# Unread TensorE products put into three idle stretches of a convolution and attention network

### Which function is being tuned?

```python
x = x + _L0_conv_ref(_gn(x), ...)      # kernels made from each image's mean
x = x + _L1_conv_ref(_gn(x))           # 3x3 box sums of each channel
t = _to_tokens(x)                      # 4096 tokens of 128 channels
t = t + _L2_attn_ref(_ln_t(t), ...)    # softmax attention, 8 heads
t = t + _L2_ffn_ref(_ln_t(t), ...)     # 8 experts, 2 chosen for each token
t = t + _L3_attn_ref(_ln_t(t), ...)    # linear attention
t = t + _L3_ffn_ref(_ln_t(t), ...)     # 8 wider experts

def _gn(v): ...                        # (v - mean) / sqrt(var + eps) in groups of 4 channels
def _L3_attn_ref(x, Wq, Wkv):
    Q, K = elu(q) + 1, elu(k) + 1
    KV = einsum('nshd,nshv->nhdv', K, v / N)
    Z = 1 / (einsum('nlhd,nhd->nlh', Q, K.sum(axis=1)) + EPS)
    return einsum('nlhd,nhdv,nlh->nlhv', Q, KV, Z) * N
```

### What does the change do?

It adds calls of `keep_warm` at seven places: three products around the group statistics of the box stage, four in the first image of softmax attention, five at the start of linear attention and one behind its first transpose. Where `top.X` is given, the products read `X` instead of `T`. Nothing else is changed.

```diff
@@ box_conv, tensor
             nc.tensor.matmul(MEAN, gavg[:], mean_c[:], start=True, stop=True).then_inc(mean_ps, 1)
+            keep_warm(nc, top, 1, 7)
             pe.wait_ge(var_ready, 1)
             nc.tensor.matmul(VAR, gavg[:], sq[:], start=True, stop=True).then_inc(var_ps, 1)
+            keep_warm(nc, top, 2, 7)
             pe.sem_inc(tok_ps, 4)
@@ softmax_attention, tensor
             project_v(0, 0)
+            keep_warm(nc, top, 2, 6, top.X)
             transpose(1, 1)
             two_maxima(0, 0, 0)
+            keep_warm(nc, top, 1, 6, top.X)
             two_maxima(0, 0, 2)
             project_q(1, 1, True)
             project_k(1, 1)
...
             two_maxima(0, 0, 4)
+            keep_warm(nc, top, 1, 6, top.X)
@@ linear_attention, tensor
         def _(pe):
+            keep_warm(nc, top, 5, 7, top.X)
             pe.wait_ge(w_in, 2 * 16)
@@ linear_attention, tensor, transpose
                 ins.then_inc(xT_ps, 1)
+                if first:
+                    keep_warm(nc, top, 1, 7, top.X)
```

### What does the profiler show before the change?

One profiled execution on the slowest core, in us unless ns is written; L12 is line 12 of the kernel. 1 busy time (PEld: TensorE's weight loads), 2 busy tenths in 40 slices (PEclk: granted clock), 3 DMA queues, 4 the chain that ended last, 5 costly groups with the idle time before them and its releaser, 6 DMA issues. The chain is left out here.

```text
span 816.8 us, 17562 instructions
## 1 busy us (share of the span) xinstructions
PE 674.4 (83%) x4961; PEld 520.3 (64%) x4961; DVE 530.7 (65%) x1717; ACT 437.7 (54%) x1167; POOL 393.5 (48%) x455
## 2 busy tenths in 40 slices
PE   3797877988888872689999376783899999999996
PEld 1454755666666651357888255662788888888882
DVE  7654865799999985377777479978633333433334
ACT  2241544788888861365555377758454444444435
POOL 5500424378888865056666400010267676776740
PEclk9898896999999995799999779985599999999999
DMA  6100000011111113363332322004011111111108
GB/s 216 56 2 19 8 1 1 14 41 55 53 45 50 50 58 92 94 185 107 87 90 79 102 65 65 2 19 189 11 42 45 46 47 44 49 45 46 49 23 308
DMA packets 45431, 53.16 MB, mean 65 GB/s; under 512 B 9235, under 2 KB 33179, under 8 KB 45088
## 3 DMA queue, kind: packets, MB, share of 16 engines
q1 hardware_dynamic: 36480, 34.68, 14.2%
q0 software_dynamic: 8864, 17.39, 7.0%
HBM read 30.33 MB, written 18.43 MB: 60 GB/s over the span
## 5 line engine op out<-in xcount | busy, mean ns | idle before, releaser
L2357 DVE TENSOR_TENSOR f_h<-ps,f_silu 128x512 f32<-128x512 f32 x71 | 49.1, 692 | 121.5 <-ACT f_silu L2308 121.5
L2194 POOL DMA_INDIRECT d_results<-d_y,d_xg x71 | 71.1, 1001 | 65.0 <-DVE d_y L2363 35.2
L2308 ACT ACTIVATE f_silu<-ps 128x512 f32<-128x512 f32 x71 | 42.4, 597 | 108.9 <-PE ps L2247 108.8
L2187 POOL DMA_INDIRECT f_xg<-f_normed,f_gather x71 | 69.0, 972 | 56.7 <-POOLq L1855 33.4
L2194 POOL DMA_INDIRECT f_results<-f_y,f_scatter x71 | 72.0, 1015 | 46.0 <-issue 32.3
L1158 DVE TENSOR_REDUCE negmax<-ps 128x2 f32<-128x512 f32 x128 | 82.4, 686 | 12.3 <-PE ps L985 10.8
L881 ACT ACTIVATE X<-ps 128x512 f32<-128x512 f32 x128 | 69.7, 601 | 27.7 <-PE ps L1004 27.7
L2268 PE MATMUL ps<-f_w_out,f_hT 128*128 x568 | 75.2, 276 | 0.6 <-DVE f_y L2363 0.6
L1790 POOL DMA_INDIRECT d_rows<-d_row_buffers,d_slot x64 | 62.7, 979 | 24.2 <-issue 14.6
L2268 PEld LDWEIGHTS ps<-f_w_out,f_hT 128*128 128x128 f32 x568 | 69.0, 192 | 0.9 <-issue 0.9
L2247 PE MATMUL ps<-f_w_high,f_x_high 128*128 x142 | 50.9, 440 | 0.0
(11 more groups left out here) (368 smaller groups left out, 1909.3 us busy)
## 6 DMA issues: line engine op xcount, KB each, us to landing
d_xg<-d_rows SPq DMA_DIRECT2D x71, 66.0 KB
d_row_buffers<-T SPq DMA_DIRECT2D x32, 128.0 KB, 2.4
f_raw<-in_f_in SPq DMA_DIRECT2D x16, 256.0 KB, 2.9
e_yg<-d_results SPq DMA_DIRECT2D x16, 256.0 KB, 2.7
f_ys<-f_results SPq DMA_DIRECT2D x8, 512.0 KB, 6.5
X<-in_x SPq DMA_DIRECT2D x4, 512.0 KB, 5.3
d_raw<-in_d_in SPq DMA_DIRECT2D x8, 256.0 KB, 2.9
f_w_out<-in_f_out SPq DMA_DIRECT2D x1, 2048.0 KB, 7.6
```

What stands on the lines that cost most here:

```text
L2187: nc.gpsimd.indirect_dma_start(xg[:, n % 4, :], None, moe.xn_dram, bass.IndirectOffsetOnAxis(ap=moe.gather[:, n:n + 1], axis=0)).then_inc( ...
L2194: nc.gpsimd.indirect_dma_start(moe.y_dram, bass.IndirectOffsetOnAxis(ap=at, axis=0), y[:, n % RING, :], None, bounds_check=TOK * moe.TOP - ...
L2308: nc.scalar.activation(silu[:, n % 2, :], GATE(n), ACT.Silu).then_inc(silu_ready, 1)
L2357: nc.vector.tensor_tensor(h[:, n % 2, :], UP(n), silu[:, n % 2, :], ALU.mult).then_inc(h_ready, 1)
```

### How fast was the old version?

| what | value |
|---|---|
| time, median of 3 runs (lowest to highest) | 819.05 us (818.71 to 820.31) |
| time of the profiled execution | 818.61 us |
| its span | 816.8 us |
| TensorE busy | 674.4 us (83%) |
| VectorE busy | 530.7 us (65%) |
| ScalarE busy | 437.7 us (54%) |
| GpSimd busy | 393.5 us (48%) |
| mean granted TensorE clock | 0.924 |

### Did it help?

About level: a run takes 0.42% less time than it did.

The changed kernel took 814.91 us (median of 19 runs, 810.13 to 820.80), the kernel before 818.86 us (median of 19 runs beside them, 816.19 to 821.54). The medians differ by 3.95 us; the ratio estimated from all these runs is 0.9958 with a 95% interval of 0.9940 to 0.9975, which is a gain of 3.4 us, between 2.0 and 4.9. The prediction was 813.7 us, in a range of 810.5 to 817.3, which is a gain of about 5.3 us.

What follows compares the result with a forecast made beforehand. Where the change acts, TensorE was taken to wait for other engines and then run at 1.2 GHz, setting softmax attention's pace. 4 + 2 - 0.3 - 0.4 gave about 5.3 us won: 813.7 us, between 810.5 and 817.3.

Steps and rivals of the forecast that it cites:

- 4 us from softmax attention: Softmax attention, first image: TensorE at 2.4 instead of 1.2 GHz wins 3 us, plus 1 us for the projections before.
- 2 from linear attention: Linear attention's opening: two transpose periods fall from 5.02 to 3.52 us, 3.0 us in all, of which 2 are counted.
- 0.3 and 0.4 lost to the added products: Costs: about 0.3 us for softmax attention's added products, 0.4 us for the box stage's product between mean and variance.
- the clock, once held through the opening: Softmax attention from 134 us on: 10.6 us of low-clock TensorE work becomes 5.3 at 2.4 GHz; 3 us counted.
- the 1 us forecast: Softmax attention, the projections ahead of the first period: 1 us won by the higher clock.
- the discount for VectorE: Linear attention: VectorE sets the later pace, so only 2 of the 3.0 us from two shorter periods are counted.
- the five products cost nothing: Start of linear attention: the five opening products lie in a wait of 13 us and cost nothing.
- a faster start of TensorE was put at little: Box stage: VectorE, busy 3.93 of 4 us, sets the pace, so a faster start of TensorE brings little.

Runs made afterwards that it cites:

- what the second shows: The whole change measured again, unaltered, against the kernel before on another chip than the other experiments: 812.60 us (6 runs) beside 818.67, ratio 0.9932.

### Why was the prediction right, and where its terms were not?

**The main cause** of the gain is the opening of linear attention. With the clock at 2.4 GHz from the first transpose on, the stretch from its first to its fifth transpose took 12.56 us instead of 15.59, which is 3.03 us of the 4.46 us that the four touched stretches won in the traces. The change took 3.4 us off the time (ratio 0.9958, 0.9940 to 0.9975). With the products of linear attention alone the stretch took 12.58 us, and the kernel 2.0 us less than before (0.2 to 3.7). With all the products but these it took 15.60 and 14.09 us in two profiles, and the kernel showed no gain (ratios 1.0017, 0.9995 to 1.0038, and 0.9989, 0.9962 to 1.0016).

**The time came near** (813.7 us forecast, 814.91 measured), and in part by luck. The gain of about 5.3 us that was forecast lies above what the first measurement shows (3.4 us, 2.0 to 4.9) and inside what the second shows (5.6 us, 3.6 to 7.5). The parts of the sum were not right: it had 4 us from softmax attention, 2 from linear attention, and 0.3 and 0.4 lost to the added products. The traces of the kernels before and after show 1.0 us won in softmax attention, 3.0 in linear attention and 0.5 in the box stage. Errors in both directions met.

**Softmax attention: 4 us forecast, 0 to 1.3 in the traces.** The step that failed is that the clock, once held through the opening (from the start of the stage to its first score product), would hold through the first period (from there to the score product of the second image). By 130.5 us it had fallen, after waits of 0.59, 0.23 and 0.93 us, and the period took 13.86 us instead of 14.15. The size of the term was right: with four more unread products inside the period, which hold the clock at 1.00, the period took 10.93 us, and opening and period together 28.55 us against 32.44 before. That is 3.9 us where 4 were forecast. So the period that the change left at 13.86 us was held up by TensorE's clock; the change put no product where it falls. The opening was near the 1 us forecast: 18.29 us before and 19.29 in another profile without these products, 17.61 to 17.64 in all six profiles with them. How much of softmax attention's 0.97 us the change itself won isn't shown, because the profile with linear attention's products alone took 31.48 us for opening and period, and the changed kernel 31.47: without the products the clock fell earlier there, but also rose earlier.

**Linear attention: 2 us forecast, 3.03 in the trace.** The term was mis-sized by the discount for VectorE. VectorE may set the pace of later images, which no run tested, but the time won in the first images isn't given back: the kernel was 5.03 us ahead at the first transpose, 8.06 at the fifth and 8.07 at the eighth (497.13 us before, 489.06 after). Two periods of 5.02 us that become 3.52 were the whole sum. That the five products cost nothing held: they ended 1.03 us before the first transpose. Four of the five may be worth little, though: with one of them the stretch took 13.11 us in a single run, the product behind the first transpose filling the wait there. As the clock also rose early once without any of these products (14.09 us), this isn't settled.

**Box stage: 0.4 us lost by forecast, 0.46 won in the trace.** The product between mean and variance did hold the variance up: 2.00 us from one product to the other against 1.70, and up to 2.30 us in other profiles with it. The step that failed is taking VectorE's 3.93 of 4 us, read from the middle of the stage, for its opening too, where a faster start of TensorE was put at little. From the first transpose to the start of softmax attention the stage took 27.19 to 27.21 us in the six profiles with the products, where the first transposes run at the full clock, and 27.79 and 28.40 us in the two without, where they run at the low one. The whole stage took 33.03 to 33.47 us with the products, 33.61 and 34.22 without.

**What the forecast did not see: the clock falls by chance elsewhere.** Two profiles of the same code up to the box stage differ by 3.72 us there; 2.94 us of it are one group of products that took 7.08 us in one, where the clock fell to 0.50 near 28 us, and 4.14 us in the other, where it stayed at 1.00. The periods of softmax attention from the second on took 166.4 to 166.7 us in six profiles, and 170.58 and 171.20 in two, where the clock stayed at 0.50 for some 16 us. The part of the kernel outside the four touched stretches lies between 731.2 and 741.3 us in the eight profiles. The times show it too: of the 19 runs of the changed kernel the fastest took 810.13 us at a mean granted clock of 0.944, the slowest 820.80 us at 0.928. The Trainium skill, page "TensorE: Matmul & The Clock Gate", Part 1, states that the window of its activity monitor runs free of the kernel's start, so that the point where the clock changes varies from run to run. The profiles agree in the varying, and no run shows the monitor itself. The same page of the Trainium skill, in its section "Why this matters for your kernels", advises to leave no long idle gaps between bursts of products. In this kernel that was not enough: the waits in the first period of softmax attention were all below 1 us, and the clock fell.

**What stays open.** The box stage, the softmax opening and the first period took 64.5 to 64.7 us together in the five profiles that have just the change's products there, and 66.05 and 65.70 us in the two without, so the products won 1.0 to 1.5 us in the traces. The times do not show it: with these products alone the two measurements gave no gain, the first (0.9995 at its lower end) leaves 1.0 us out, and the second (0.9962) allows 1.5. The kernel with four more products in the first period won 2.9 us there and no more in time than the plain change (ratios 0.9952 and 0.9958). In both of these kernels a profile shows the fall of the clock in the last periods of softmax attention. Whether an earlier arrival there makes this fall more frequent, or the few profiles met it by chance, wasn't tested: no run filled those periods.

### What carries over to other kernels?

Price a clock that is kept up only in the stretch in which it is kept up, and follow the granted clock to the next place where TensorE waits: here, what was won in an opening did not hold the clock in the period behind it. Where the stretch is a chain through TensorE, as in a pipeline that is filling, count the whole difference of the periods, without a discount for an engine that sets the pace later. Judge such a change by its own stretches in several profiles of both kernels, since the clock can fall and rise at other times in the kernel before as well, and by many runs: the clock falls by chance in other places too, and moves a single run by more than the change does.

### What did the runs show of the hardware?

The granted clock fell without any long wait: in the first period of softmax attention the waits were 0.59, 0.23 and 0.93 us, and with four unread products in this period it stayed at 1.00. The same code met the fall in some executions only, near 28 us (2.94 us longer) and in the last two periods of softmax attention (4.1 to 4.8 us longer). The stretch up to the box stage and the periods of softmax attention from the second on make up 8.3 of the 10.1 us between the longest and the shortest untouched part. In the opening of linear attention without added products it was the rise that came at different times: 14.09 us in one profile, 15.59 and 15.60 in two.
